# A two-layer spectral and graph convolution on one core: the first matrix unit loaded and split in four pieces, the small inputs as one later block

## Chip, cores and metric

The kernel runs on one core of a Trainium2 chip. The metric is the device time of one execution in microseconds (us). Three executions of the kernel before took 559.71 to 560.08 us, with a median of 560.0.

## What is computed

With `x` of 4096x128 and a matrix `adj` of 4096x4096, all in 32-bit floats:

```
coefs = exp(-evals * max(t, 1e-8))
x1    = layernorm(x + adj @ (coefs[:, None] * (adj.T @ x)))
d     = adj.sum(axis=1) ** -0.5            (0 where it would be infinite)
x2    = layernorm(x1 + (d[:, None] * adj * d[None, :]) @ x1 @ W.T + b)
```

The layernorms run over the 128 columns and have no weights. The matrix is read three times: once as it is (for `adj.T @ x`), twice transposed.

## The kernel before

The matrix is read in units of 128 partitions by 2048 floats (1 MB), 64 units to a pass and 192 in all. A unit of the first pass is half a tile of 128 rows of `adj`: unit 2t holds columns 0 to 2047 of tile t and unit 2t+1 the others, in rows that lie 16 KB apart in DRAM. A unit of the two other passes is a dense block of 1 MB in DRAM. Ten buffers `raw` hold what was loaded.

Each float is split in two so that TensorE can multiply nearly in full precision. ScalarE copies a unit to `high`, rounded to the short format (`split_high`, L215 in pass one, where it also sums the rows into `row_parts`, L218 later). VectorE subtracts it from `raw` and writes `low` (`split_low`, L515). The node values `x` are split in the same way, a group of four tiles (128x512) at a time, into `stat_high` (L229) and `stat_low` (L522). There are six `high` and five `low` buffers. TensorE takes three times four matmuls of 512 columns for each unit: `stat_low` by `high` (L347 in pass one), `stat_high` by `high` (L350) and `stat_high` by `low` (L354). In the later passes the same three stand at L385, L388 and L394. Pass one sums into all eight banks of PSUM, four for each half of the columns.

`load` on SP's queue issues one DMA for each unit, in order. From unit 10 on it waits until the unit ten places back was split (`low_ready`). `load_x(0)` stands ahead of unit 0 and brings the first four tiles of `x` (256 KB). Another 256 KB is loaded in front of units 2, 10, 18 and so on. `reload_x` brings `x` again as two DMAs of 1 MB near the end of pass two, for the residual (`add_residual`, L535).

ScalarE's queue opens with four small DMAs: `evals` (16 KB), `t` (one float to each of 128 partitions), `w_t` (64 KB) and `b` (the same 512 bytes to each partition). `t` and `evals` are used by VectorE behind unit 3 (L603, L605) and by ScalarE's exponential behind unit 4 (L279); its result `coefs` is first used at the end of pass one, and `w_t` and `b` in pass three. Every engine works through its list in the order written, and semaphores join the lists.

Of the kernel before, what the change touches and what calls it, by code (L numbers as in the profile page):

```python
# [5 lines left out]
def spectral_gcn_kernel(  # L6
# [3 lines left out]
    adj_t: bass.AP,  # L10
    evals: bass.AP,
    t: bass.AP,
    w_t: bass.AP,
    b: bass.AP,
    out: bass.AP,
):


# [11 lines left out]
    P = nc.NUM_PARTITIONS  # L30
    C = w_t.shape[0]
    N = adj.shape[0]
    TILES = N // P
    BANKS = 8
# [14 lines left out]
    NORMS = 2 * GROUPS  # L49
    EPS = 1e-5  # L50
    PAIRED = 3
    HALF = GROUP // 2
# [11 lines left out]
    with ctx:  # L64
        def sb(name, shape, dt=fp32):
            return ctx.enter_context(nc.sbuf_tensor(name, shape, dt))

        def sem(name):
            return ctx.enter_context(nc.semaphore(name))
# [9 lines left out]
        identity = sb("identity", [P, P])  # L79
        w_t_sb = sb("w_t_sb", [C, C])  # L80
        bias_row = sb("bias_row", [P, C])
        evals_sb = sb("evals_sb", [P, TILES])
        t_sb = sb("t_sb", [P, 1])
        t_eff = sb("t_eff", [P, 1])
        decay = sb("decay", [P, TILES])
        coefs = sb("coefs", [P, TILES])
        row_parts = sb("row_parts", [P, TILES, HALVES])
        row_sum = sb("row_sum", [P, TILES])
        row_zero = sb("row_zero", [P, TILES])
# [14 lines left out]

        x_loaded = [sem(f"x_loaded{g}") for g in range(GROUPS)]
        x_back = [sem(f"x_back{h}") for h in range(HALVES)]
        small_loaded = sem("small_loaded")
        weights_loaded = sem("weights_loaded")
        raw_loaded = [sem(f"raw_loaded{s}") for s in range(RAWS)]
# [31 lines left out]
        stored = sem("stored")  # L141

        block = ctx.enter_context(nc.Block())

        def tiles_of(g):
# [8 lines left out]
        @block.sync  # L154
        def _(sp):
            def load_x(g):
                cols = slice(g * GROUP * C, (g + 1) * GROUP * C)
                sp.dma_start(nodes[:, tiles_of(g), :], group_tiles(x[:, cols])).then_inc(x_loaded[g], 16)
# [12 lines left out]

            def reload_x(h):
                sp.wait_ge(stat_ready, GROUPS + (h + 1) * GROUPS // HALVES)
                rows = slice(h * TILES // HALVES, (h + 1) * TILES // HALVES)
                sp.dma_start(nodes[:, rows, :], x.rearrange("p (t c) -> p t c", t=TILES)[:, rows, :])\
                    .then_inc(x_back[h], 16)
# [24 lines left out]

        @block.scalar
        def _(act):
            act.dma_start(evals_sb[:, :], evals).then_inc(small_loaded, 16)
            act.dma_start(t_sb[:, :], t.partition_broadcast(P)).then_inc(small_loaded, 16)
            act.dma_start(w_t_sb[:, :], w_t).then_inc(weights_loaded, 16)
            act.dma_start(bias_row[:, :], b.partition_broadcast(P)).then_inc(weights_loaded, 16)

            def split_high(u):
                act.wait_ge(raw_loaded[u % RAWS], 16 * (u // RAWS + 1))  # L210
# [124 lines left out]
        @block.tensor  # L335
        def _(pe):
            def row_products(u):
                tile, h = divmod(u, HALVES)
# [108 lines left out]
            pe.wait_ge(constants_ready, 3)  # L447
            for u in range(PASS - HALVES):
                row_products(u)
# [18 lines left out]

            pe.wait_ge(weights_loaded, 32)
            for u in range(ends[0] + 1, UNITS - 1):  # L470
# [11 lines left out]
        def _(pool):  # L482
# [6 lines left out]

            pool.wait_ge(row_step, 4)  # L490
            pool.tensor_tensor(row_pow[:, :], row_safe[:, :], minus_half[:, :], ALU.pow).then_inc(row_pow_ready, 1)  # L491
# [11 lines left out]
        def _(dve):  # L503
            steps = [0]

            def step_done(instruction):
                instruction.then_inc(norm_step, 1)
                steps[0] += 1
                dve.wait_ge(norm_step, steps[0])

            def split_low(u):
# [114 lines left out]
            for u in range(PASS + 6, PASS + LAST + LOWS):  # L626
# [4 lines left out]
                if u == PASS + 2 * BANKS:  # L631
                    dve.wait_ge(high_ready, PASS)
                    dve.tensor_tensor(row_sum[:, :], row_parts[:, :, 0], row_parts[:, :, 1], ALU.add)\
                        .then_inc(row_step, 1)
                    dve.wait_ge(row_step, 1)
                    dve.tensor_scalar(row_zero[:, :], row_sum[:, :], 0.0, None, ALU.is_equal).then_inc(row_step, 1)
                    dve.tensor_scalar(row_keep[:, :], row_sum[:, :], 0.0, None, ALU.not_equal).then_inc(row_step, 1)
                    dve.wait_ge(row_step, 3)
                    dve.tensor_tensor(row_safe[:, :], row_sum[:, :], row_zero[:, :], ALU.add).then_inc(row_step, 1)  # L639
# [19 lines left out]
            dve.wait_ge(bank_read, 2 * BANKS)  # L659
            dve.wait_ge(weights_loaded, 32)  # L660
            for u in range(2 * PASS + LOWS, ends[0] + LOWS + 1):
# [76 lines left out]
```

## Time and profile before

| | |
|---|---|
| median of three executions | 560.0 us |
| the profiled execution, its own time | 559.82 us |
| its span, first to last instruction | 558.0 us |
| TensorE busy | 540.2 us (97%) |
| VectorE busy | 497.2 us (89%) |
| ScalarE busy | 434.4 us (78%) |
| read from and written to DRAM | 208.19 MB, mean 373 GB/s |
| mean granted TensorE clock | 0.995 of full speed |

PE is TensorE's matmul part and PEld its weight loads, DVE is VectorE, ACT ScalarE, POOL GpSimd. SPq and ACTq are the queues in which SP and ScalarE issue DMAs; the traffic of SP's DMAs is q1 and that of ScalarE's q10. The profiled execution lasted 1.8 us longer than its span.

### The profile page before, as it was taken

The numbers are of one execution on the slowest core, as the hardware profiler recorded it, in microseconds if no ns is written. First come the engines' busy times: TensorE is split into PE (matmuls) and PEld (weight loads), VectorE is DVE, ScalarE is ACT, GpSimd is POOL, SyncE is SP. The second block draws the span as 40 slices with busy tenths as digits, with TensorE's granted clock in tenths as the row PEclk, the third lists the DMA queues.
The fourth block names the chain that finished last, engine by engine and source line by source line (L and its number), as shares of the span: only waits on it lengthen the run. The fifth ranks groups of instructions, "written<-read, shape, count | busy, mean of one in ns | idle before, by whom it ended". The sixth has DMA issues, their size and how long they took to land.

```text
span 558.0 us, 6512 instructions
## 1 busy us (share of the span) xinstructions
PE 540.2 (97%) x2444; PEld 447.6 (80%) x2444; DVE 497.2 (89%) x459; ACT 434.4 (78%) x401; POOL 46.5 (8%) x25
## 2 busy tenths in 40 slices
PE   2999999999999999999999999999999999999994
PEld 2788888888888888888888888788888888888884
DVE  3889899899898799888888888998999999999996
ACT  4778778877877967777777677879888879888665
POOL 0000000000000000500000000221021020120243
PEclk9999999999999999999999999999999999999997
DMA  7999999999999999999999999988999999996012
GB/s 282 425 419 420 420 420 418 422 418 420 420 422 419 422 421 423 419 422 420 423 421 419 420 422 420 390 319 328 365 383 427 409 355 407 379 371 257 0 59 94
DMA packets 30991, 208.19 MB, mean 373 GB/s; under 512 B 3696, under 2 KB 4208, under 8 KB 6128
## 3 DMA queue, kind: packets, MB, share of 16 engines
q1 hardware_dynamic: 30384, 207.63, 91.4%
q8 instruction: 19, 0.31, 0.2%
q10 hardware_dynamic: 576, 0.15, 0.1%
q14 instruction: 12, 0.10, 0.1%
HBM read 205.67 MB, written 2.10 MB: 372 GB/s over the span
## 4 chain that ended last, share of the span: by engine, by line
PE 90%; DVE 3%; DMA 2%; ACT 1%; issue 1%; POOL 0%; SPq 0%; POOLq 0%; ACTq 0%; DVEq 0%
PE bank L394 20%; PE bank L385 20%; PE bank L388 20%; PE bank L354 10%; PE bank L350 10%; PE bank L347 10%; DMA raw<-in_adj_dram 2%; DVE low L515 1%; PE bank L436 1%; DVE stats L540 1%; DVE nodes L566 1%; PE bank L444 0%; ACT high L218 0%; POOL rstd L494 0%; ACT high L215 0%
## 5 line engine op out<-in xcount | busy, mean ns | idle before, releaser
L515 DVE TENSOR_TENSOR low<-raw,high 128x2048 fp32r<-128x2048 f32 x192 | 436.8, 2289 | 45.3 <-ACT high L215 19.8
L218 ACT ACTIVATE high<-raw 128x2048 fp32r<-128x2048 f32 x128 | 243.2, 1915 | 58.8 <-PE bank L394 57.2
L215 ACT ACTIVATE high<-raw 128x2048 fp32r<-128x2048 f32 x64 | 122.9, 1921 | 36.4 <-DMA raw<-in_adj_dram 36.4
L394 PE MATMUL bank<-low,stat_high 128*128 128x512 f32 x508 | 137.3, 392 | 0.0
L385 PE MATMUL bank<-high,stat_low 128*128 128x512 f32 x508 | 136.2, 390 | 0.0
L388 PE MATMUL bank<-high,stat_high 128*128 128x512 f32 x508 | 135.9, 389 | 0.0
L388 PEld LDWEIGHTS bank<-high,stat_high 128*128 128x128 f32 x508 | 95.4, 188 | 20.0
L385 PEld LDWEIGHTS bank<-high,stat_low 128*128 128x128 f32 x508 | 95.2, 188 | 19.7
L394 PEld LDWEIGHTS bank<-low,stat_high 128*128 128x128 f32 x508 | 94.3, 188 | 18.7
L347 PE MATMUL bank<-high,stat_low 128*128 128x512 f32 x248 | 67.4, 394 | 10.1 <-ACT high L215 10.1
L350 PE MATMUL bank<-high,stat_high 128*128 128x512 f32 x248 | 66.8, 392 | 0.0
L354 PE MATMUL bank<-low,stat_high 128*128 128x512 f32 x248 | 66.4, 390 | 0.2 <-DVE low L515 0.2
L347 PEld LDWEIGHTS bank<-high,stat_low 128*128 128x128 f32 x248 | 46.9, 190 | 20.2 <-issue 10.5
L494 POOL TENSOR_TENSOR rstd<-var_eps,minus_half 128x4 f32<-128x4 f32 x15 | 36.9, 2460 | 280.1 <-DVE var_eps L545 280.1
L350 PEld LDWEIGHTS bank<-high,stat_high 128*128 128x128 f32 x248 | 47.1, 190 | 9.9
L354 PEld LDWEIGHTS bank<-low,stat_high 128*128 128x128 f32 x248 | 46.5, 188 | 10.2 <-DVE low L515 0.6
L266 ACT ACTIVATE nodes<-nodes,shift,rstd 128x128 f32<-128x128 f32 x63 | 25.9, 483 | 4.8 <-DVE shift L549 3.6
L491 POOL TENSOR_TENSOR row_pow<-row_safe,minus_half 128x32 f32<-128x32 f32 x1 | 7.4, 7419 | 224.5 <-DVE row_safe L639 224.5
L243 ACT ACTIVATE evac<-bank 128x512 f32<-128x512 f32 x23 | 13.6, 595 | 14.5 <-PE bank L394 13.3
L256 ACT ACTIVATE scaled<-nodes,d_shift,d_rstd 128x128 f32<-128x128 f32 x32 | 13.1, 481 | 3.0 <-DVE d_shift L554 3.0
L522 DVE TENSOR_TENSOR stat_low<-nodes,stat_high 128x512 fp32r<-128x512 f32 x16 | 11.0, 685 | 4.9 <-ACT stat_high L229 4.9
L540 DVE BATCH_NORM_STATS2 stats<-nodes 128x6 f32<-128x128 f32 x64 | 13.9, 279 | 0.1
(53 smaller groups left out, 134.9 us busy)
## 6 DMA issues: line engine op xcount, KB each, us to landing
raw<-in_adj_t_dram SPq DMA_DIRECT2D x128, 1024.0 KB, 8.7
raw<-in_adj_dram SPq DMA_DIRECT2D x64, 1024.0 KB, 21.3
nodes<-in_x_dram SPq DMA_DIRECT2D x8, 256.0 KB, 21.2
nodes<-in_x_dram SPq DMA_DIRECT2D x2, 1024.0 KB, 9.9
out_dram<-nodes SPq DMA_DIRECT2D x7, 256.0 KB, 2.0
out_dram<-nodes SPq DMA_DIRECT2D x2, 128.0 KB, 1.8
w_t_sb<-in_w_t_dram ACTq DMA_DIRECT2D x1, 64.0 KB, 9.2
bias_row<-in_b_dram ACTq DMA_DIRECT2D x1, 64.0 KB, 10.6
```

What stands on the lines that cost most here:

```text
L215: act.activation(high[u % HIGHS][:, :], raw[u % RAWS][:, :], ACT.Copy, accum_out=row_parts[:, tile:tile + 1, h]).then_inc(high_ready, 1)
L218: act.activation(high[u % HIGHS][:, :], raw[u % RAWS][:, :], ACT.Copy).then_inc(high_ready, 1)
L266: last = act.activation(rows, rows, ACT.Identity, bias=shift[:, c, m:m + 1], scale=rstd[:, c, m:m + 1])
L347: pe.matmul(psum[h * HALF_BANKS + q][:, :], s_low, a_high[:, cols], start=(tile == 0), stop=False)
L350: pe.matmul(psum[h * HALF_BANKS + q][:, :], s_high, a_high[:, cols], start=False, stop=False)
L354: mm = pe.matmul(psum[h * HALF_BANKS + q][:, :], s_high, a_low[:, cols], start=False, stop=False)
L385: pe.matmul(psum[k][:, :], s_low[:, m, :], a_high[:, cols], start=(g == 0 and m == 0), stop=False)
L388: pe.matmul(psum[k][:, :], s_high[:, m, :], a_high[:, cols], start=False, stop=False)
L394: mm = pe.matmul(psum[k][:, :], s_high[:, m, :], a_low[:, cols], start=False, stop=(g == GROUPS - 1 and m == GROUP - 1))
L494: pool.tensor_tensor(rstd[:, c, :], var_eps[:, c, :], minus_half[:, 0:GROUP], ALU.pow)\
L515: dve.tensor_tensor(low[u % LOWS][:, :], raw[u % RAWS][:, :], high[u % HIGHS][:, :].bitcast(fp32), ALU.subtract).then_inc(low_ready, 1)
L540: last = dve.bn_stats(stats[:, c, m, :], nodes[:, g * GROUP + m, :])
```

## The change

The layout in DRAM changes. Every unit of pass one becomes 128 rows of 8 KB with 512 unused bytes after each row. `x` is laid out by groups, 128 rows of 2 KB for each, so that a reload has four pieces of 2 KB per partition instead of one of 8 KB. `evals`, `t`, `w_t` and `b` are put side by side as 128 rows of 1156 bytes, with `t` and `b` repeated in every row.

SP first issues unit 0 as four DMAs of 256 KB, one for each bank of columns, then unit 1, then tiles 1 to 3 of `x` (192 KB), then the rest. Later groups of `x` are loaded in front of units 4, 12, 20 and so on. The small block is one DMA in front of unit 40. ScalarE's queue opens with one DMA alone, tile 0 of `x` (64 KB, rows of 512 bytes).

The split of unit 0 and its matmuls go piece by piece, three matmuls for a bank before the next. The other tiles of `x` are split behind unit 1. The row sums of unit 0 come as four numbers, which two more VectorE instructions add in pass two. `t`, `evals` and the exponential move from units 3 and 4 to units 44 and 45.

```diff
             def load(u):
...
-                    tile, h = divmod(s, HALVES)
-                    source = adj[tile * P:(tile + 1) * P, h * UNIT:(h + 1) * UNIT]
+                    source = adj[s * P:(s + 1) * P, 0:UNIT]
...
-            load_x(0)
-            for u in range(UNITS):
-                if u < PASS and u % BANKS == 2 and u // BANKS + 1 < GROUPS:
+            for q in range(HALF_BANKS):
+                cols = slice(q * BANK, (q + 1) * BANK)
+                sp.dma_start(raw[0][:, cols], adj[0:P, cols]).then_inc(first_raw_loaded[q], 16)
+            load(1)
+            sp.dma_start(nodes[:, 1:GROUP, :], x[0:P, C:GROUP * C].rearrange("p (m c) -> p m c", m=GROUP - 1))\
+                .then_inc(x_loaded[0], 16)
+            for u in range(2, UNITS):
+                if u < PASS and u % BANKS == 4 and u // BANKS + 1 < GROUPS:
                     load_x(u // BANKS + 1)
+                if u == SMALL:
+                    sp.dma_start(small_sb[:, :], small).then_inc(small_loaded, 16)
...
         def _(act):
-            act.dma_start(evals_sb[:, :], evals).then_inc(small_loaded, 16)
-            act.dma_start(t_sb[:, :], t.partition_broadcast(P)).then_inc(small_loaded, 16)
-            act.dma_start(w_t_sb[:, :], w_t).then_inc(weights_loaded, 16)
-            act.dma_start(bias_row[:, :], b.partition_broadcast(P)).then_inc(weights_loaded, 16)
+            act.dma_start(nodes[:, 0, :], x[0:P, 0:C]).then_inc(first_x_loaded, 16)
+
+            def first_high(q):
+                cols = slice(q * BANK, (q + 1) * BANK)
+                act.wait_ge(first_raw_loaded[q], 16)
+                act.activation(high[0][:, cols], raw[0][:, cols], ACT.Copy, accum_out=first_parts[:, q:q + 1])\
+                    .then_inc(high_ready if q == HALF_BANKS - 1 else first_high_ready, 1)
...
-            stat_high_part(0)
-            for u in range(PASS):
+            act.wait_ge(first_x_loaded, 16)
+            act.activation(stat_high[0][:, 0, :], nodes[:, 0, :], ACT.Copy).then_inc(first_stat_high, 1)
+            for q in range(HALF_BANKS):
+                first_high(q)
+            split_high(1)
+            act.wait_ge(x_loaded[0], 16)
+            act.activation(stat_high[0][:, 1:GROUP, :], nodes[:, 1:GROUP, :], ACT.Copy).then_inc(stat_high_ready, 1)
+            for u in range(2, PASS):
                 split_high(u)
-                if u == 4:
+                if u == SMALL + 5:
...
+            def first_products():
+                s_high, s_low = stat_high[0][:, 0, :], stat_low[0][:, 0, :]
+                for q in range(HALF_BANKS):
+                    cols = slice(q * BANK, (q + 1) * BANK)
+                    if q == HALF_BANKS - 1:
+                        pe.wait_ge(high_ready, 1)
+                    else:
+                        pe.wait_ge(first_high_ready, q + 1)
+                    pe.matmul(psum[q][:, :], s_high, high[0][:, cols], start=True, stop=False)
+                    if q == 0:
+                        pe.wait_ge(first_stat_ready, 1)
+                    pe.matmul(psum[q][:, :], s_low, high[0][:, cols], start=False, stop=False)
+                    if q == HALF_BANKS - 1:
+                        pe.wait_ge(low_ready, 1)
+                    else:
+                        pe.wait_ge(first_low_ready, q + 1)
+                    mm = pe.matmul(psum[q][:, :], s_high, low[0][:, cols], start=False, stop=False)
+                mm.then_inc(products_done, 1)
...
+            def first_low(q):
+                cols = slice(q * BANK, (q + 1) * BANK)
...
+                dve.tensor_tensor(low[0][:, cols], raw[0][:, cols], high[0][:, cols].bitcast(fp32), ALU.subtract)\
+                    .then_inc(low_ready if q == HALF_BANKS - 1 else first_low_ready, 1)
...
-            stat_low_part(0)
-            for u in range(PASS):
+            dve.wait_ge(first_stat_high, 1)
+            dve.tensor_tensor(stat_low[0][:, 0, :], nodes[:, 0, :], stat_high[0][:, 0, :].bitcast(fp32),
+                              ALU.subtract).then_inc(first_stat_ready, 1)
+            for q in range(HALF_BANKS):
+                first_low(q)
+            split_low(1)
+            dve.wait_ge(stat_high_ready, 1)
+            dve.tensor_tensor(stat_low[0][:, 1:GROUP, :], nodes[:, 1:GROUP, :],
+                              stat_high[0][:, 1:GROUP, :].bitcast(fp32), ALU.subtract).then_inc(stat_ready, 1)
+            for u in range(2, PASS):
                 split_low(u)
-                if u == 3:
-                    dve.wait_ge(small_loaded, 32)
+                if u == SMALL + 4:
+                    dve.wait_ge(small_loaded, 16)
...
+    unit, gap = group * bank, partitions
+    rows = _np.zeros((n // unit * n, unit + gap), adj.dtype)
+    rows[:, :unit] = adj.reshape(tiles, partitions, n // unit, unit).transpose(0, 2, 1, 3).reshape(-1, unit)
```

## Rows read from the trace of the kernel before

**Rows 1.** The page: shares of the chain that ended last, by engine.

```profile
PE 90%; DVE 3%; DMA 2%; ACT 1%; issue 1%; POOL 0%; SPq 0%; POOLq 0%; ACTq 0%; DVEq 0%
```

**Rows 2.** The chain in order of time to 25 us: start, us, what.

```profile
2.58 12.47 DMA raw<-in_adj_dram
...
15.08 2.01 ACT high L215 x2
...
17.11 2.30 DVE low L515
...
19.46 1.19 PE bank L354 x4
20.65 0.92 PE bank L347 x4
...
23.38 0.91 PE bank L347 x4
```

**Rows 3.** Timeline to 20 us: start, us, engine, line, operation, [idle before it, releaser].

```profile
4.27 0.63 ACT L229 ACTIVATE stat_high<-nodes 128x512 fp32r<-128x512 f32 x1 [0.37 <-DMA nodes<-in_x_dram]
...
8.00 1.91 ACT L215 ACTIVATE high<-raw 128x2048 fp32r<-128x2048 f32 x1 [3.10 <-DMA raw<-in_adj_dram]
...
10.14 2.04 PE L347 MATMUL bank<-high,stat_low 128*128 128x512 f32 x4 [10.14 <-ACT high L215]
10.70 1.91 ACT L215 ACTIVATE high<-raw 128x2048 fp32r<-128x2048 f32 x1 [0.70 <-DMA raw<-in_adj_dram]
...
13.44 1.09 PE L354 MATMUL bank<-low,stat_high 128*128 128x512 f32 x4
...
19.46 0.76 PEld L354 LDWEIGHTS bank<-low,stat_high 128*128 128x128 f32 x4 [0.59 <-DVE low L515]
```

**Rows 4.** DMA view, 4.5 to 7.2 us: packets of the stretch, and q10's.

```profile
DMA packets 160, 0.61 MB, mean 225 GB/s; under 512 B 86, under 2 KB 86, under 8 KB 86
...
q10 hardware_dynamic: 79, 0.00, 1.3%
```

**Rows 5.** DMA view, 7.2 to 9.7 us.

```profile
DMA packets 263, 1.03 MB, mean 410 GB/s; under 512 B 48, under 2 KB 143, under 8 KB 144
```

**Rows 6.** DMA view, 9.7 to 11.5 us.

```profile
DMA packets 344, 0.53 MB, mean 297 GB/s; under 512 B 47, under 2 KB 195, under 8 KB 319
```

**Rows 7.** DMA view, 30 to 32 us.

```profile
DMA packets 219, 0.83 MB, mean 417 GB/s; under 512 B 28, under 2 KB 28, under 8 KB 147
```

**Rows 8.** DMA issues by line: size of each, us from issue to landing.

```profile
w_t_sb<-in_w_t_dram ACTq DMA_DIRECT2D x1, 64.0 KB, 9.2
bias_row<-in_b_dram ACTq DMA_DIRECT2D x1, 64.0 KB, 10.6
evals_sb<-in_evals_dram ACTq DMA_DIRECT2D x1, 16.0 KB, 3.7
t_sb<-in_t_dram ACTq DMA_DIRECT2D x1, 0.5 KB, 7.1
```

**Rows 9.** ScalarE's timeline: units 3, 4, 9, 10 and 66, and the first bank.

```profile
17.56 1.92 ACT L215 ACTIVATE high<-raw 128x2048 fp32r<-128x2048 f32 x1 [0.48 <-DMA raw<-in_adj_dram]
20.05 1.93 ACT L215 ACTIVATE high<-raw 128x2048 fp32r<-128x2048 f32 x1 [0.49 <-DMA raw<-in_adj_dram]
...
32.49 1.92 ACT L215 ACTIVATE high<-raw 128x2048 fp32r<-128x2048 f32 x1 [0.48 <-DMA raw<-in_adj_dram]
35.65 1.92 ACT L215 ACTIVATE high<-raw 128x2048 fp32r<-128x2048 f32 x1 [1.15 <-DMA raw<-in_adj_dram]
...
178.92 1.92 ACT L218 ACTIVATE high<-raw 128x2048 fp32r<-128x2048 f32 x1 [0.56 <-DMA raw<-in_adj_t_dram]
181.86 1.96 ACT L243 ACTIVATE evac<-bank 128x512 f32<-128x512 f32 x3 [1.02 <-PE bank L369]
```

**Rows 10.** The page: VectorE's split of four tiles, busy and mean ns of one.

```profile
L522 DVE TENSOR_TENSOR stat_low<-nodes,stat_high 128x512 fp32r<-128x512 f32 x16 | 11.0, 685 | 4.9 <-ACT stat_high L229 4.9
```

**Rows 11.** VectorE's timeline in pass two.

```profile
231.18 2.29 DVE L515 TENSOR_TENSOR low<-raw,high 128x2048 fp32r<-128x2048 f32 x1 [0.43 <-PE bank L394]
```

More of the change, by code:

```diff
@@ L10, in spectral_gcn_kernel @@
     adj_t: bass.AP,
[L11 to L14, printed above, removed]
+    small: bass.AP,
     out: bass.AP,
@@ L30, in spectral_gcn_kernel @@
     P = nc.NUM_PARTITIONS
-    C = w_t.shape[0]
-    N = adj.shape[0]
-    TILES = N // P
+    C = P
+    TILES = small.shape[1] - 2 * C - 1
+    N = TILES * P
     BANKS = 8
@@ L50, in spectral_gcn_kernel @@
     EPS = 1e-5
+    SMALL = 5 * BANKS
     PAIRED = 3
@@ L79, in spectral_gcn_kernel @@
         identity = sb("identity", [P, P])
[L80 to L83, printed above, removed]
+        small_sb = sb("small_sb", [P, TILES + 1 + 2 * C])
         t_eff = sb("t_eff", [P, 1])
@@ L87, in spectral_gcn_kernel @@
         row_parts = sb("row_parts", [P, TILES, HALVES])
+        first_parts = sb("first_parts", [P, HALF_BANKS])
+        first_pairs = sb("first_pairs", [P, HALVES])
         row_sum = sb("row_sum", [P, TILES])
@@ L105, in spectral_gcn_kernel @@
         x_loaded = [sem(f"x_loaded{g}") for g in range(GROUPS)]
+        first_x_loaded = sem("first_x_loaded")
+        first_raw_loaded = [sem(f"first_raw_loaded{q}") for q in range(HALF_BANKS)]
+        first_stat_high = sem("first_stat_high")
+        first_stat_ready = sem("first_stat_ready")
+        first_high_ready = sem("first_high_ready")
+        first_low_ready = sem("first_low_ready")
         x_back = [sem(f"x_back{h}") for h in range(HALVES)]
         small_loaded = sem("small_loaded")
-        weights_loaded = sem("weights_loaded")
         raw_loaded = [sem(f"raw_loaded{s}") for s in range(RAWS)]
@@ L141, in spectral_gcn_kernel, with load_count @@
         stored = sem("stored")
+        evals_sb = small_sb[:, 0:TILES]
+        t_sb = small_sb[:, TILES:TILES + 1]
+        w_t_sb = small_sb[:, TILES + 1:TILES + 1 + C]
+        bias_row = small_sb[:, TILES + 1 + C:TILES + 1 + 2 * C]
         block = ctx.enter_context(nc.Block())
+        def load_count(u):
+            return 16 * (u // RAWS + (u % RAWS != 0))
         def tiles_of(g):
@@ L156, in load_x @@
             def load_x(g):
[L157 to L158 removed]
+                sp.dma_start(nodes[:, tiles_of(g), :], group_tiles(x[g * P:(g + 1) * P, :])).then_inc(x_loaded[g], 16)
             def load(u):
@@ L173, in reload_x @@
                 sp.wait_ge(stat_ready, GROUPS + (h + 1) * GROUPS // HALVES)
-                rows = slice(h * TILES // HALVES, (h + 1) * TILES // HALVES)
-                sp.dma_start(nodes[:, rows, :], x.rearrange("p (t c) -> p t c", t=TILES)[:, rows, :])\
-                    .then_inc(x_back[h], 16)
-            load_x(0)
-            for u in range(UNITS):
-                if u < PASS and u % BANKS == 2 and u // BANKS + 1 < GROUPS:
+                groups = slice(h * GROUPS // HALVES, (h + 1) * GROUPS // HALVES)
+                sp.dma_start(nodes.rearrange("p (g m) c -> p g (m c)", g=GROUPS)[:, groups, :],
+                             x.rearrange("(g p) n -> p g n", p=P)[:, groups, :]).then_inc(x_back[h], 16)
+            for q in range(HALF_BANKS):
[6 more added lines that the diff above has]
+                if u < PASS and u % BANKS == 4 and u // BANKS + 1 < GROUPS:
                     load_x(u // BANKS + 1)
+                if u == SMALL:
+                    sp.dma_start(small_sb[:, :], small).then_inc(small_loaded, 16)
                 if u == PASS + LAST:
@@ L447, in _ @@
             pe.wait_ge(constants_ready, 3)
-            for u in range(PASS - HALVES):
+            first_products()
+            for u in range(1, PASS - HALVES):
                 row_products(u)
@@ L467, in _ @@
                 bank_products(u)
-            pe.wait_ge(weights_loaded, 32)
+            pe.wait_ge(small_loaded, 16)
             for u in range(ends[0] + 1, UNITS - 1):
@@ L488, in _ @@
                 .then_inc(constants_ready, 1)
-            pool.wait_ge(row_step, 4)
+            pool.wait_ge(row_step, 6)
             pool.tensor_tensor(row_pow[:, :], row_safe[:, :], minus_half[:, :], ALU.pow).then_inc(row_pow_ready, 1)
@@ L509, in step_done @@
                 dve.wait_ge(norm_step, steps[0])
+            def first_low(q):
+                cols = slice(q * BANK, (q + 1) * BANK)
+                if q == HALF_BANKS - 1:
+                    dve.wait_ge(high_ready, 1)
+                else:
+                    dve.wait_ge(first_high_ready, q + 1)
+                dve.tensor_tensor(low[0][:, cols], raw[0][:, cols], high[0][:, cols].bitcast(fp32), ALU.subtract)\
+                    .then_inc(low_ready if q == HALF_BANKS - 1 else first_low_ready, 1)
             def split_low(u):
@@ L632, in _ @@
                     dve.wait_ge(high_ready, PASS)
+                    dve.tensor_tensor(first_pairs[:, :], first_parts[:, 0:HALVES], first_parts[:, HALVES:HALF_BANKS],
+                                      ALU.add).then_inc(row_step, 1)
+                    dve.wait_ge(row_step, 1)
+                    dve.tensor_tensor(row_parts[:, 0, 0:1], first_pairs[:, 0:1], first_pairs[:, 1:2], ALU.add)\
+                        .then_inc(row_step, 1)
+                    dve.wait_ge(row_step, 2)
                     dve.tensor_tensor(row_sum[:, :], row_parts[:, :, 0], row_parts[:, :, 1], ALU.add)\
                         .then_inc(row_step, 1)
-                    dve.wait_ge(row_step, 1)
+                    dve.wait_ge(row_step, 3)
                     dve.tensor_scalar(row_zero[:, :], row_sum[:, :], 0.0, None, ALU.is_equal).then_inc(row_step, 1)
                     dve.tensor_scalar(row_keep[:, :], row_sum[:, :], 0.0, None, ALU.not_equal).then_inc(row_step, 1)
-                    dve.wait_ge(row_step, 3)
+                    dve.wait_ge(row_step, 5)
                     dve.tensor_tensor(row_safe[:, :], row_sum[:, :], row_zero[:, :], ALU.add).then_inc(row_step, 1)
@@ L659, in _ @@
             dve.wait_ge(bank_read, 2 * BANKS)
-            dve.wait_ge(weights_loaded, 32)
+            dve.wait_ge(small_loaded, 16)
             for u in range(2 * PASS + LOWS, ends[0] + LOWS + 1):
@@ L716 @@
     tiles, group = n // partitions, bank // partitions
+    unit, gap = group * bank, partitions
+    rows = _np.zeros((n // unit * n, unit + gap), adj.dtype)
+    rows[:, :unit] = adj.reshape(tiles, partitions, n // unit, unit).transpose(0, 2, 1, 3).reshape(-1, unit)
     laid_out = {
-        "x": x.reshape(tiles, partitions, c).transpose(1, 0, 2).reshape(partitions, tiles * c),
-        "adj": adj,
+        "x": x.reshape(tiles // group, group, partitions, c).transpose(0, 2, 1, 3).reshape(-1, group * c),
+        "adj": rows,
         "adj_t": adj.T.reshape(n // bank, group, partitions, n // bank, bank).transpose(0, 3, 2, 1, 4)
         .reshape(-1, group * bank),
-        "evals": _np.asarray(inputs["L0_gnn_evals"]).reshape(tiles, partitions).T,
-        "t": _np.asarray(inputs["L0_gnn_t"]),
-        "w_t": _np.asarray(inputs["L1_gnn_W"]).T,
-        "b": _np.asarray(inputs["L1_gnn_b"]),
+        "small": _np.concatenate([
+            _np.asarray(inputs["L0_gnn_evals"]).reshape(tiles, partitions).T,
+            _np.broadcast_to(_np.asarray(inputs["L0_gnn_t"]).reshape(1, 1), (partitions, 1)),
+            _np.asarray(inputs["L1_gnn_W"]).T,
+            _np.broadcast_to(_np.asarray(inputs["L1_gnn_b"]).reshape(1, c), (partitions, c)),
+        ], axis=1),
     }
```

2 lines of the change are left out of this document (1 added, 1 removed).

## The prediction, made before the changed kernel ran

> **What bounds the kernel now.** I read the page first. TensorE is 90% of the chain that ended last and DMA 2% [rows 1]. A change to such a kernel pays where TensorE waits, so I went to the chain in order of time, at its start [rows 2]. Until 15.08 us the chain is the DMA that brings unit 2. Then come ScalarE's split, VectorE's, and the last four matmuls of unit 2 at 19.46. From 20.65 on, the first matmuls of unit 3, the chain is TensorE alone, one unit each 2.72 us: 0.91 for four matmuls, three times, and 20.65 to 23.38 is one unit. At that rate three units are 8.2 us of work, so 12.5 us of the 20.65 are start-up. That is the place where this change can pay, and what sets its end is the landing of unit 2.
>
> The timeline fills in what came before [rows 3]. The first `x` has landed by 4.27, unit 0 by 8.00, unit 1 by 10.70, unit 2 by 15.08. TensorE starts at 10.14, spaces its first matmuls 0.41 us apart (eight of them from 10.14 to 13.44), and 0.23 later on (0.92 for four). The page's granted clock does not show this start, so I go by the spacing.
>
> Behind unit 2 SP's loads form a full stream: unit 3 at 17.56 and unit 4 at 20.05, so 2.49 us for 1 MB. Unit 10 with 256 KB of `x` ahead of it comes 3.16 after unit 9, so those 256 KB cost 0.67 [rows 9]. From unit 4 to unit 66 (178.92) are 62 units and seven such loads, 158.9 us, so 2.49 a unit all along. The stream thus needs 2.49 + 0.67/8 = 2.57 us per unit, TensorE 2.72. The loads gain 0.15 us per unit, and ScalarE still waits for DMA at unit 66 while TensorE no longer does.
>
> **How tight the units behind unit 2 are.** For unit 2, 2.03 us pass from landing to the start of `low` (15.08 to 17.11), 2.30 for `low` and 0.05 to TensorE's start, 4.38 in all [rows 2]. TensorE wants `low` 1.81 (two times four matmuls) after it begins a unit, so a unit must land 2.57 us ahead of its first matmul. Unit 3 did so with 0.5 to spare (20.65 - 17.56 - 2.57), unit 4 with 0.75 (23.37 - 20.05 - 2.57), unit 10 with 1.5 (39.7 - 35.65 - 2.57).
>
> **The change: bytes ahead of unit 2.** Before: 256 KB of `x`, unit 0, unit 1, 256 KB of `x`, plus 144 KB in ScalarE's queue. After: 64 KB, unit 0, unit 1, 192 KB, and nothing else. That is 256 KB less of `x` and 144 KB less of small inputs; at 0.67 per 256 KB this is 0.67 + 0.38 = 1.05 us. For unit 4 and later the `x` moves back ahead of them and only the 0.38 stay. This is the sure part.
>
> **The change: the holes in the start-up stream.** The small inputs share the sixteen DMA engines with the units. From 4.5 to 7.2 us the engines moved 225 GB/s and q10 had 79 packets of nearly no bytes [rows 4]: that is `t`, issued at 1.17, which took 7.1 us to land [rows 8], all of unit 0's transfer. From 7.2 to 9.7, with `w_t` beside unit 1, the rate was 410 [rows 5]. From 9.7 to 11.5, with `b` beside it and the second `x`, 297 [rows 6]. Against 417 [rows 7] the two holes are (417 - 225) x 2.7 = 518 KB and (417 - 297) x 1.8 = 216 KB, or 1.24 and 0.52 us. The change takes both causes away if the causes are `t` and `b`. What speaks for it is that the first hole ends about when `t` lands, and that unit 1, in rows of the same distance, ran at full rate. Against it, unit 0 is also the first large transfer, and an engine may start slowly whatever the other queue does. The ends are 0 and 1.76 us. I take the upper one for the holes, since the row nearest in kind (unit 1, with only the larger packets of `w_t` beside it) ran full.
>
> The Trainium skill (DMA: Bandwidth & Descriptors, Specifications) says that below 512 bytes an engine reads, modifies and writes. By it `evals` in 128 bytes and `t` in 4 are the costly ones and `w_t` and `b` not. The trace agrees for `t` and `w_t` [rows 4, 5] and not for `b` [rows 6]; by the rule alone the second hole would stay, 0.5 us less gain.
>
> **The change: landing times.** In place of the first `x` (256 KB with 2 KB rows and the 16 KB of `evals` beside it, landed at 4.27 [rows 3]) stand the first piece, of the same shape, and 64 KB beside it. I let both land at 4.3 to 4.4, as `evals` did (0.74 + 3.7, [rows 8]). The next three pieces follow at 0.67 at most: 4.95, 5.6, 6.25. Unit 1 is at 8.75, the other `x` at 9.25, unit 2 at 11.75, unit 3 at 14.25. Then with 0.67 for `x` unit 4 is at 17.4, and units 5 to 8 are at 19.9, 22.4, 24.9 and 27.35. Unit 2 is 3.3 us earlier than 15.08, unit 4 2.65 earlier than 20.05. Pieces with 2 KB rows could be slower than units: 30 to 32 us, with 119 such packets, ran at 417 [rows 7], while 9.7 to 11.5 ran at 297 [rows 6]. By the latter three pieces lose 0.8 us; I take the former, since nothing shares the engines.
>
> The Trainium skill has a rule that speaks against pieces (DMA: Bandwidth & Descriptors, Bandwidth: batch DMAs to 1 MiB and more, since a DMA alone has a fixed cost near 2.0 us). If each of the four paid it in turn, unit 0 would end 6 us later. The trace shows DMAs queued behind each other and 256 KB of `x` in the stream at 0.67 us [rows 9], so I give this no weight in the sum.
>
> **The change: the engines at the start.** ScalarE stood ready 0.37 before the first `x` landed, behind four issues of its own [rows 3]; now there is one. Its cost by width is 0.63 for 512 columns and 1.91 for 2048 [rows 3], so 0.85 ns a column and 0.30 for tile 0. VectorE's is 0.685 [rows 10] and 2.30 [rows 2], so 0.28 for tile 0 and 0.55 for three tiles. ScalarE: tile 0 from 4.4 to 4.75, then four pieces of 0.63 + 0.12 for the sum (2.03 less 1.91) to 7.75. Unit 0 costs it 3.0 instead of 2.0, but it would wait for unit 1 until 8.75 anyway, so 1.0 of cover is left. TensorE starts at 5.6 instead of 10.14. With eight matmuls at 0.41, four at 0.23 and short waits it ends unit 0 at about 10.0, ahead of unit 1's `high` (8.75 + 2.03 = 10.8). So the slow first matmuls, 8 x 0.18 = 1.5 us, no longer lie on the path.
>
> Unit 1: `high` 10.8, `low` 13.1. Then ScalarE splits three tiles of `x` (0.55, to 11.35, before unit 2 lands at 11.75), and so does VectorE (to 13.65, before unit 2's `high` at 13.8). Unit 2: `high` 13.8, `low` 16.1, and its last matmuls take 1.19 as before [rows 2], so unit 3 begins at 17.35. Before it was 20.65: 3.3 us gained, the whole of unit 2's earlier landing.
>
> Can the next units follow? Unit 4 has `low` at 17.4 + 4.38 = 21.8 and TensorE asks at 17.35 + 2.72 + 1.81 = 21.9. Unit 5: 24.3 against 24.6. Unit 6, behind the split of the next `x` on ScalarE: 26.85 against 27.3. Unit 7, behind the same on VectorE (0.69): 29.8 against 30.0. After that the spare time grows by 0.15 a unit. It is 0.1 at unit 4 and 0.2 at unit 7, so a small lateness costs; I take 0.2 off for that: 3.1 us. It is also near the most there is, since from there VectorE and the stream set the pace.
>
> **Moved work that costs nothing.** The small block in front of unit 40 is 148 KB, 0.38 us of the stream; TensorE reaches unit 40 at 20.65 + 37 x 2.72 = 121 and unit 40 lands near 20.05 + 36 x 2.49 + 4 x 0.67 = 112.4, so some 6 us are to spare. Behind it in SP's queue stand units 40 on, all loaded that far ahead. Without cover it would cost 0.38. The exponential sits behind unit 45 with the same one unit between VectorE and ScalarE as before; 0.4 us of waiting at most, with units in hand. At the end of pass one ScalarE splits unit 66 as it lands, from 178.92 to 180.84, and reads the first bank at 181.86, after 1.02 of idling [rows 9]. TensorE comes 3.1 earlier, unit 66 2.65 - 0.38 = 2.27 earlier, so 0.2 is left: no wait. The two extra VectorE instructions add numbers of 128x2 and 128x1. The nearest row is the 0.28 of 128 columns worked out above, so 0.6 at most, and VectorE idles 0.43 a unit in pass two [rows 11]: hidden within two units. `x` reloaded in 2 KB rows moves the same bytes, and the stream of 30 to 32 us shows such rows at full rate [rows 7]. If it cost a tenth more it would be 0.25 us of a stream that is ahead. All that follows hangs on TensorE and moves as a whole.
>
> **Sum.** 559.8 - 3.1 = 556.7 for an execution like the profiled one, which lay 0.2 under the median of 560.0; against the median I forecast 556.9 us.
>
> **The rivals.** (1) The first hole is the engines' own start and stays. Unit 2 lands at 13.0, the gain is 2.0: 558.0. It fits the rows just as well except that nothing in them names such a start. (2) Only the bytes count, or the pieces lose what the second hole returns: unit 2 lands at 14.05, the gain is 1.0, 559.0, not told from no change. (3) Slower: the new layout of pass one lowers the rate of the whole stream. The stream has 2.57 of 2.72 us, so from 6% on DMA becomes the bound of pass one. At 360 GB/s instead of 417, 14% less, a unit and its share of `x` take 2.98, and 60 units lose 0.26 each, 15.6 us; less the gain this is 573. Against it, the stream keeps 2.49 a unit through strided and, at units 64 to 66, dense rows [rows 9], so layout does not show. The Trainium skill (DMA: Bandwidth & Descriptors, Latency and other measured facts) says of row pitches of large powers of two that a pad of 192 bytes did not help and one of 4 KiB did; at 16 KB the rate here is full, so the gap of 512 bytes has nothing to mend and the sum is the same with or without it. (4) TensorE, with gaps of 0.5 to 1 us around units 0 to 2, keeps the spacing of 0.41 longer. Units 1 and 2 would take 4.9 us each, unit 3 would begin near 21, and little is gained: 560. Against it, a gap of 0.59 left it at 0.23 before ([rows 3], 19.46, and 0.92 for the next four [rows 2]).
>
> **How the numbers follow.** Forecast 0.50, rival 1 0.22, rival 2 0.12, rival 3 0.05, rival 4 0.06, other 0.05. A measurement of this kernel tells 0.2%, that is 1.1 us, from no change. The forecast and rival 1 are beyond that, rival 2 is mostly within. Faster 0.80, same 0.12, slower 0.08. The range goes from 556.0 (the sum with a landing 0.4 better and the runs' own spread) to 559.1, which takes in rivals 1 and 2.
>
> **What would show it.** In the profile after: the first piece at ScalarE near 4.7, unit 1 near 8.8, unit 2 near 11.8, and unit 3's first matmul (L347's successor) near 17.5, with TensorE unbroken behind it. The DMA rate from 4.5 to 11.5 should be over 400 GB/s. It would be wrong if that rate stays near 225 in the stretch of the pieces (rivals 1 and 2), if ScalarE's waits in pass one become longer than 0.5 for each unit (rival 3), or if TensorE's spacing at 15 us is 0.41 (rival 4).

## The result: 2.2 us faster, where 3.1 were forecast

The changed kernel took 557.63 us (median of six executions, 557.48 to 558.34) against 559.86 beside it. The ratio is 0.9961, with a 95% interval of 0.9949 to 0.9973. Timed again beside the experiments below it took 558.19 against 560.09, 0.9969 (0.9957 to 0.9980). The forecast was 556.9 in a range of 556.0 to 559.1: the side and the range hold, the gain was 2.2 and 1.9 instead of 3.1.

The page after, for the chain by engine, which answers to [rows 1]:

```profile
PE 90%; DVE 5%; DMA 1%; ACT 1%; issue 1%; POOL 0%; SPq 0%; POOLq 0%; DVEq 0%; ACTq 0%
```

The chain in order of time, after, answers to [rows 2] (start, us, what; L396, L399 and L403 are the old L347, L350 and L354):

```profile
2.58 7.67 DMA raw<-in_adj_dram
10.28 2.01 ACT high L239 x2
12.32 2.30 DVE low L574
14.66 1.20 PE bank L403 x4
...
17.68 1.20 PE bank L403 x4
18.87 0.92 PE bank L396 x4
...
23.43 1.10 PE bank L403 x4
24.53 0.92 PE bank L396 x4
```

The landing at the head of the chain is now that of unit 1. Unit 3 begins at 18.87, 1.8 earlier than before and 1.5 later than the 17.35 worked out. Unit 4 waits a little for its `low` (1.10 instead of 0.91), after which unit 5 begins 1.6 earlier than before. The other 0.3 of the 1.9 us between the two spans arise in the last 35 us; before, VectorE stood there for 0.28 us in front of a split with nothing in the profile to hold it.

ScalarE's timeline after, which answers to [rows 3, 9]:

```profile
4.58 0.31 ACT L299 ACTIVATE stat_high<-nodes 128x128 fp32r<-128x128 f32 x1 [2.13 <-DMA nodes<-in_x_dram]
4.80 0.61 ACT L230 ACTIVATE high<-raw 128x512 fp32r<-128x512 f32 x1
...
7.53 0.63 ACT L230 ACTIVATE high<-raw 128x512 fp32r<-128x512 f32 x1 [0.80 <-DMA raw<-in_adj_dram]
...
10.28 1.91 ACT L239 ACTIVATE high<-raw 128x2048 fp32r<-128x2048 f32 x1 [2.02 <-DMA raw<-in_adj_dram]
...
13.27 1.92 ACT L239 ACTIVATE high<-raw 128x2048 fp32r<-128x2048 f32 x1 [0.58 <-DMA raw<-in_adj_dram]
...
15.78 1.92 ACT L239 ACTIVATE high<-raw 128x2048 fp32r<-128x2048 f32 x1 [0.50 <-DMA raw<-in_adj_dram]
...
18.93 1.92 ACT L239 ACTIVATE high<-raw 128x2048 fp32r<-128x2048 f32 x1 [1.15 <-DMA raw<-in_adj_dram]
```

The first piece came as forecast (4.80 against 4.75). The fourth is at 7.53 instead of 6.25, and from there each landing is 1.5 late: unit 1 at 10.28 for 8.75, unit 2 at 13.27 for 11.75, unit 3 at 15.78 for 14.25, unit 4 at 18.93 for 17.4. So all that is missing was lost before unit 1 had landed, while the pieces came in. The DMA view shows it, in the stretch of [rows 4], 4.5 to 7.2 us:

```profile
DMA packets 278, 0.83 MB, mean 308 GB/s; under 512 B 31, under 2 KB 31, under 8 KB 225
...
q1 hardware_dynamic: 278, 0.83, 103.6%
```

The engines are no longer idle: q1 fills their time (103.6% by the view's count), and yet 308 GB/s come out of it, not 417. The stretch holds the pieces and the head of unit 1 together, here and in the table below.

### The profile page after: what moved, and what is told of

Same layout as the page of the kernel before. It is cut to its first block, busy times and chain, and to the rows that moved or that the text cites. A ratio compares the mean times of both kernels' runs of the same rounds, so it can differ in the third digit from the quotient of the medians.

```text
span 556.1 us, 6526 instructions
## 1 busy us (share of the span) xinstructions
PE 541.6 (97%) x2444; PEld 447.9 (81%) x2444; DVE 497.7 (90%) x465; ACT 434.7 (78%) x408; POOL 46.5 (8%) x25
## 4 chain that ended last, share of the span: by engine, by line
PE 90%; DVE 5%; DMA 1%; ACT 1%; issue 1%; POOL 0%; SPq 0%; POOLq 0%; DVEq 0%; ACTq 0%
PE bank L443 19%; PE bank L434 19%; PE bank L437 19%; PE bank L403 10%; PE bank L399 10%; PE bank L396 10%; DVE low L574 2%; DMA raw<-in_adj_dram 1%; PE bank L485 1%; DVE stats L599 1%; DVE nodes L625 1%; DVE moments L602 0%; POOL rstd L544 0%; ACT high L239 0%; PE bank L418 0%
## 5 line engine op out<-in xcount | busy, mean ns | idle before, releaser
L396 PE MATMUL bank<-high,stat_low 128*128 128x512 f32 x244 | 65.4, 390 | 1.6 <-ACT high L239 1.6
L403 PE MATMUL bank<-low,stat_high 128*128 128x512 f32 x244 | 65.7, 391 | 0.2 <-DVE low L574 0.2
L399 PE MATMUL bank<-high,stat_high 128*128 128x512 f32 x244 | 65.3, 389 | 0.0
L544 POOL TENSOR_TENSOR rstd<-var_eps,minus_half 128x4 f32<-128x4 f32 x15 | 38.9, 2592 | 279.3 <-DVE var_eps L604 279.3
L396 PEld LDWEIGHTS bank<-high,stat_low 128*128 128x128 f32 x244 | 45.7, 188 | 11.6 <-ACT high L239 2.1
L403 PEld LDWEIGHTS bank<-low,stat_high 128*128 128x128 f32 x244 | 45.6, 188 | 10.7 <-DVE low L574 1.3
L399 PEld LDWEIGHTS bank<-high,stat_high 128*128 128x128 f32 x244 | 45.8, 188 | 9.6
L541 POOL TENSOR_TENSOR row_pow<-row_safe,minus_half 128x32 f32<-128x32 f32 x1 | 5.4, 5442 | 223.4 <-DVE row_safe L712 223.4
L239 ACT ACTIVATION_READ_ACCUMULATOR high<-raw 128x1 f32 x63 | 11.5, 183 | 0.0
```

Of the source, the lines that this page charges most:

```text
L396: pe.matmul(psum[h * HALF_BANKS + q][:, :], s_low, a_high[:, cols], start=(tile == 0), stop=False)
L399: pe.matmul(psum[h * HALF_BANKS + q][:, :], s_high, a_high[:, cols], start=False, stop=False)
L403: mm = pe.matmul(psum[h * HALF_BANKS + q][:, :], s_high, a_low[:, cols], start=False, stop=False)
L544: pool.tensor_tensor(rstd[:, c, :], var_eps[:, c, :], minus_half[:, 0:GROUP], ALU.pow)\
```

## The experiments

Theory A when they began: the pieces' small packets are slow at the start. Theory B: the start is slow whatever is loaded. Two questions stood beside it: what the small inputs had cost, and whether the gap in the rows does anything. The number in brackets behind a kernel's name is its job: what has the same number was timed together, on one chip, beside the same runs of the kernel before. The landings and rates come from one profiled execution of each.

| kernel | us, median (executions) | ratio to before | unit 1, unit 2 at ScalarE | 4.5 to 7.2 us, GB/s |
|---|---|---|---|---|
| changed, again (job 1) | 558.19 (6) | 0.9969 (0.9957 to 0.9980) | 9.96, 12.98 | 299 |
| unit 0 in one DMA (1) | 556.96 (5) | 0.9947 (0.9933 to 0.9961) | 9.15, 11.78 | 409 |
| small DMAs back (1) | 559.15 (11) | 0.9983 (0.9975 to 0.9992) | 11.56, 14.55 | 206 |
| before, small inputs moved alone (1) | 558.54 (9) | 0.9975 (0.9966 to 0.9985) | 9.71, 13.25 | 419 |
| no gap (2) | 558.00 (5) | 0.9967 (0.9954 to 0.9979) | 9.91, 12.87 | 308 |
| pieces dense in DRAM (2) | 556.90 (5) | 0.9948 (0.9935 to 0.9960) | 8.64, 11.65 | 398 |
| unit 0 in two DMAs (2) | 556.60 (5) | 0.9944 (0.9931 to 0.9958) | 9.12, 12.08 | 387 |
| many identity matmuls (2) | 559.09 (11) | 0.9987 (0.9978 to 0.9996) | 9.99, 12.99 | 316 |
| `t` alone back (3) | 558.28 (6) | 0.9968 (0.9956 to 0.9980) | 10.01, 12.97 | 305 |
| rows as before, 16 KB apart (3) | 556.82 (5) | 0.9947 (0.9933 to 0.9961) | 8.94, 12.00 | 425 |
| fewer identity matmuls (3) | 557.88 (5) | 0.9963 (0.9951 to 0.9976) | 9.99, 12.98 | 308 |
| dense pieces and identity matmuls (3) | 557.15 (5) | 0.9946 (0.9933 to 0.9958) | 9.56, 12.53 | 384 |

**The changed kernel again.**

> The changed kernel once more, timed beside the experiments on one chip, so that they can be compared with it. Both theories: 557.6 us, 2.2 us under the kernel before; in the profile unit 1 lands at 10.3 us, unit 2 at 13.3, unit 3's first matmul comes near 18.8.

Units 1 to 4 land 0.3 us earlier than in the first profile and the first piece 0.6 earlier (4.21). But the profiled execution was the slowest of the six (559.39), and the windows (us, busy us by engine, PEclk, DMA share, GB/s) show why:

```profile
9.00:11.00 2.00, 0.53 (x2) 0.19 (x1) 0.00 (x0) 1.04 (x1) 0.00 (x0) 1.00 1.03 428
11.00:13.00 2.00, 0.98 (x2) 0.84 (x3) 1.00 (x1) 1.40 (x4) 0.00 (x0) 0.57 1.04 438
13.00:15.00 2.00, 2.00 (x6) 1.59 (x5) 1.76 (x2) 1.99 (x2) 0.00 (x0) 0.50 0.99 407
15.00:17.00 2.00, 2.00 (x6) 1.54 (x6) 1.98 (x1) 1.55 (x1) 0.00 (x0) 0.50 1.06 441
17.00:19.00 2.00, 2.00 (x8) 1.60 (x7) 1.82 (x2) 0.84 (x3) 0.00 (x0) 0.72 0.98 410
```

TensorE had done unit 0 by 9.5 and stood idle for 2.5 us until unit 1's `high` at 12.0. The granted clock fell to 0.50, 1.2 GHz, and unit 1 took 5.3 us and unit 2 3.2, against 3.4 and 3.0 in the first profile. Unit 3 began at 20.6, as in the kernel before: the start gained nothing in this execution (the cost of rival 4 of the prediction). The idle stretch was longer than the first profile's 1.6 us because unit 0's matmuls began 0.6 earlier and came to the closer spacing sooner.

**Unit 0 in one DMA.**

```diff
-            for q in range(HALF_BANKS):
-                cols = slice(q * BANK, (q + 1) * BANK)
-                sp.dma_start(raw[0][:, cols], adj[0:P, cols]).then_inc(first_raw_loaded[q], 16)
+            sp.dma_start(raw[0][:, :], adj[0:P, 0:UNIT]).then_inc(first_raw_loaded[0], 16)
...
-                act.wait_ge(first_raw_loaded[q], 16)
+                act.wait_ge(first_raw_loaded[0], 16)
```

> The changed kernel with unit 0 loaded by one DMA of 1 MB (rows of 8 KB) in place of four of 256 KB; splits and matmuls still go by pieces. Theory A, the pieces with their 2 KB packets are what is slow at the start (unit 1 landed at 10.3 instead of the predicted 8.75): unit 1 lands at 9.2 or earlier, unit 2 at 12.2 or earlier, and the time falls by 0.5 to 1.0 us against the changed kernel, since unit 0's split, begun at 7, ends before 9.7. Theory B, the DMA engines start slowly whatever they carry: unit 1 lands at 10.3 as before, unit 2 at 13.3, and the time is the same or up to 0.5 us longer.

Theory A. The rate is 409 where it was 299, and unit 2 lands at 11.78, which is the prediction's 11.75. It gains 1.2 us on the changed kernel, and its slowest execution (557.52) is faster than the other's fastest (557.75), although TensorE starts at 7.56 instead of 5.06. Its 9.15 for unit 1 is no landing: ScalarE came to it without waiting. Unit 2 is a landing:

```profile
11.78 1.92 ACT L237 ACTIVATE high<-raw 128x2048 fp32r<-128x2048 f32 x1 [0.22 <-DMA raw<-in_adj_dram]
```

**Pieces dense in DRAM.** The same four DMAs with the same 2 KB packets, from rows that follow each other.

```diff
-                sp.dma_start(raw[0][:, cols], adj[0:P, cols]).then_inc(first_raw_loaded[q], 16)
+                sp.dma_start(raw[0][:, cols], adj_first[q * P:(q + 1) * P, :]).then_inc(first_raw_loaded[q], 16)
...
+        "adj_first": adj[:partitions, :unit].reshape(partitions, group, bank).transpose(1, 0, 2).reshape(-1, bank),
```

> The changed kernel with each of unit 0's four pieces lying densely in DRAM (128 rows of 2 KB, one behind the other) instead of 2 KB out of every 8.5 KB. The whole-unit run showed that the four pieces cost 1.5 us at the start. If the small packets cost that, the pieces stay as slow: piece 4 at 7.5 us and unit 1 at 10.0 to 10.3, the same time. If it is the stride of their addresses, piece 4 is at 6.3, unit 1 near 8.8 and 1 us or more is gained.

Theory A falls in its first form. The packets are as small and the fourth piece is at 5.93, unit 1 at 8.64:

```profile
5.93 0.63 ACT L231 ACTIVATE high<-raw 128x512 fp32r<-128x512 f32 x1
...
8.64 1.91 ACT L240 ACTIVATE high<-raw 128x2048 fp32r<-128x2048 f32 x1 [1.99 <-DMA raw<-in_adj_dram]
```

What was slow is the way the pieces' rows are spread over DRAM. The other kernel with dense pieces (the last row of the table) has its fourth piece as early, at 5.88, but unit 1 only at 9.56; what held up unit 1 there stays open.

**No gap**, and **the rows of the kernel before**:

```diff
-    unit, gap = group * bank, partitions
+    unit, gap = group * bank, 0
```

> The changed kernel with the units of pass one packed without the 512 bytes between rows. If the gap does nothing (as the prediction had it): landings of unit 1, 2 and 3 within 0.4 us of the changed kernel's, 2.49 us a unit in the stream, the same time. If the gap speeds the start or the stream: unit 1 later than 10.3 or more than 2.49 a unit, and a loss over 0.5 us.

```diff
-                    source = adj[s * P:(s + 1) * P, 0:UNIT]
+                    tile, h = divmod(s, HALVES)
+                    source = adj[tile * P:(tile + 1) * P, h * UNIT:(h + 1) * UNIT]
...
-        "adj": rows,
+        "adj": adj,
```

> The changed kernel with pass one's units as they lay before, half rows of 8 KB that are 16 KB apart, instead of rows of 8 KB with 512 bytes between. The dense pieces showed that the spread of the pieces' 2 KB over DRAM is what cost 1.4 us. If any spread does it: unit 1 lands at 10 to 10.4 and the time is that of the changed kernel. If a 16 KB distance is worse than 8.5 KB, unit 1 is later than 10.7 and 0.5 us or more are lost, and then the new rows are worth that much. The stream behind keeps 2.49 us a unit either way.

Without the gap nothing changes (558.00). With the rows where they were, the pieces run at full rate. Unit 1 in this kernel, and its DMA view from 4.5 to 7.2 us:

```profile
8.94 1.91 ACT L240 ACTIVATE high<-raw 128x2048 fp32r<-128x2048 f32 x1 [1.75 <-DMA raw<-in_adj_dram]
...
DMA packets 346, 1.15 MB, mean 425 GB/s; under 512 B 35, under 2 KB 35, under 8 KB 263
```

Four of its five executions took 556.65 to 557.12 (the fifth 558.62). So 2 KB rows that stand 8 or 8.5 KB apart are slow, and those 16 KB apart or side by side are not. The new rows of the change cost it about 1.2 us; neither of the two answers that had been written down was right. Rows of 4 KB and 8 KB at the same 8.5 KB distance are not slow either (the runs with two DMAs and with one), so it takes both, the short row and the distance. Why 8 KB is the bad distance stays open: only these four were tried, and a distance other than these would tell. The Trainium skill (DMA: Bandwidth & Descriptors, Latency and other measured facts) reports copies with row pitches from 512 KiB up, at powers of two, as slow, and a pad of 4 KiB or a contiguous layout as the cure. The dense layout was fast here too (398 GB/s). That a longer distance is slower is not what these runs show: 16 KB, a power of two, gave 425 GB/s and 8.5 KB, which is none, 299 to 308.

**Unit 0 in two DMAs**, of 4 KB rows.

```diff
-            for q in range(HALF_BANKS):
-                cols = slice(q * BANK, (q + 1) * BANK)
+            for q in range(0, HALF_BANKS, 2):
+                cols = slice(q * BANK, (q + 2) * BANK)
...
-                act.wait_ge(first_raw_loaded[q], 16)
+                act.wait_ge(first_raw_loaded[q - q % 2], 16)
```

> The changed kernel with unit 0 in two DMAs of 512 KB (rows of 4 KB) instead of four. If the packets' size sets the cost (2 KB: 1.5 us, 8 KB: none), 4 KB cost about half: unit 1 lands at 9.4 to 9.6, 0.5 to 0.8 earlier, and the time falls by as much or by more where it also keeps the clock up. If each DMA has a fixed cost in turn, half of it stays too (two of four), so the two are not told apart by this run; if neither matters, unit 1 stays at 10.0 to 10.3.

Unit 1 at 9.12, and the lowest median of all: 556.60, five executions within 556.55 to 557.10. The intervals do not tell it from the other four kernels at 556.8 to 557.2. TensorE begins at 6.08 and goes on to unit 1 (11.17) within 0.1 us of ending unit 0.

**The small inputs.** All four put back into the changed kernel, then all four moved in the kernel before (the diffs show two of them):

```diff
+            act.dma_start(spare[:, 0:TILES], small[:, 0:TILES]).then_inc(spare_loaded, 16)
+            act.dma_start(spare[:, TILES:TILES + 1], small[0:1, TILES:TILES + 1].partition_broadcast(P))\
+                .then_inc(spare_loaded, 16)
...
```

> The changed kernel with the four small DMAs back in ScalarE's queue, behind tile 0 of x, as extra loads into a buffer that nobody reads. Theory A, the small packets and above all those of t hold up the engines at the start: unit 1 lands 1.2 us or more later than 10.3, and 1.2 to 1.8 us are lost. Theory B, only their bytes count: 0.3 to 0.4 us later, and 0.4 us are lost.

```diff
-            act.dma_start(evals_sb[:, :], evals).then_inc(small_loaded, 16)
-            act.dma_start(t_sb[:, :], t.partition_broadcast(P)).then_inc(small_loaded, 16)
...
+                if u == 40:
+                    sp.dma_start(evals_sb[:, :], evals).then_inc(small_loaded, 16)
+                    sp.dma_start(t_sb[:, :], t.partition_broadcast(P)).then_inc(small_loaded, 16)
...
```

> The kernel before with one part of the change: the four small DMAs are issued by SP in front of unit 40 and t, evals and the exponential are used behind units 44 and 45; all else as before. Theory A, the two holes come from t and b: unit 2 lands at 12.9 to 13.2 instead of 15.1 and 1.8 to 2 us are gained. Theory B, the holes are the engines' own start: unit 2 lands at 14.7 and 0.4 us are gained.

Put back, they move unit 1 from 9.96 to 11.56 and cost 1.0 us, less than the 1.2 to 1.8 expected. Some of that need not be their transfers: TensorE stood idle for 2.4 us ahead of unit 1 in this profile too, and the clock fell again:

```profile
15.00:17.00 2.00, 2.00 (x6) 1.51 (x6) 1.77 (x3) 1.55 (x2) 0.00 (x0) 0.50 1.05 422
```

Taken out of the kernel before, both holes of [rows 4, 6] close: 419 GB/s from 4.5 to 7.2, 403 from 9.7 to 11.5, though only 346 between them, where 410 had been. Unit 2 lands at 13.25 and 1.55 us are gained with this edit alone. The gain falls short of the 1.8 expected because TensorE, which begins at 9.37 and makes its first matmuls 0.43 apart, is now busy without a break through units 0 to 3 and sets the start itself.

> The changed kernel with one small DMA back in ScalarE's queue behind tile 0 of x: one float of t sent to each of 128 partitions, into a buffer that nobody reads (512 bytes in all). All four together had moved unit 1 from 10.0 to 11.6 us and cost 1.0 us. If the 4-byte packets of t are what holds the engines up: unit 1 lands at 11.0 to 11.5 and 0.8 to 1.0 us are lost against 558.2 or 557.6. If b, w_t and evals do it by their bytes or their repeated source row: unit 1 stays at 9.9 to 10.4 and nothing is lost.

`t` alone costs nothing that shows at the end: unit 1 at 10.01 and 558.28 us. The trace does show a dip while its packets pass, 189 GB/s from 4.5 to 5.5 us where three profiles without it have 225 to 342, but that stretch is slow for the pieces' sake anyway. So `t` alone is not what moved unit 1 by 1.6 us; that is the work of the four together or of another of them, and which one was not tried apart. The Trainium skill (DMA: Bandwidth & Descriptors, Specifications) has an engine read, modify and write below 512 bytes. The 4-byte packets of `t` fall under it and cost nothing here; those of `evals`, 128 bytes each, fall under it too and were not tried alone.

**TensorE kept busy.**

```diff
+            def keep_warm(count):
+                for _ in range(count):
+                    pe.matmul(psum[BANKS - 1][:, 0:P], identity[:, :], identity[:, :], start=True, stop=True)
...
+            keep_warm(16)
             first_products()
+            keep_warm(20)
```

> The changed kernel with TensorE kept busy by matmuls of the identity, whose result nobody reads: 16 ahead of unit 0 and 20 between units 0 and 1. In one of the two profiled executions of the changed kernel the granted clock was 0.50 from 13 to 17 us, after TensorE had stood idle for 2.5 us ahead of unit 1, and the span was 1.5 us longer; in the other it was 1.00 after 1.6 us of idling. If that fall is what differs between the runs: granted clock 1.00 throughout, unit 0's matmuls 0.23 us apart, unit 3 begins at 18.9 or earlier, and the median is 0.5 to 1.5 us under the changed kernel's in the same job (558.2). If the clock costs nothing: the same time.

> The changed kernel with fewer unread matmuls of the identity than in the run before, where they took 0.22 us each and held up unit 1 to 14.5: 8 ahead of unit 0 and 9 between units 0 and 1, so that they end by 5.1 and 11.2 us. If the fall of the granted clock after TensorE's idling is what spread the changed kernel's runs: clock 1.00 through 11 to 19 us, unit 3 begins at 18.6 to 18.9, median 557.4 to 557.8 and no run above 558.2. If not: a median of 558.2 as in the other jobs, or a spread as wide.

> Dense pieces of unit 0 together with unread matmuls of the identity, 7 ahead of unit 0 and 10 between units 0 and 1. Unit 2 lands at 11.7 as with dense pieces alone and sets unit 3's start at 17.3, so the best executions do not change (556.4). If the clock explains that kernel's slower ones (557.3): median 556.4 to 556.6. If the spread has another cause: median 556.9 as with dense pieces alone.

The first count was too high: the identity matmuls themselves ended at 14.5 and the kernel lost time. It shows one thing besides: unit 0's matmuls stood 0.23 us apart, but for the first, where they stand 0.43 apart in the changed kernel at the same granted clock of 1.00. With 8 and 9 the window 11 to 13 shows

```profile
11.00:13.00 2.00, 1.50 (x9) 1.16 (x9) 0.97 (x1) 1.43 (x4) 0.00 (x0) 1.00 1.01 426
```

and the clock stays at 1.00, 2.4 GHz, through 19 us. The median is 557.88 with runs from 557.77 to 558.57, within the changed kernel's own 557.5 to 559.4. So idling accounts for the slowest execution, and probably for more of the slow ones. Of 17 executions of the changed kernel (job 1), of the one without the gap and of the one with `t`, the five with a mean clock of 0.994 or less took 558.2 to 559.4 us, the six with 0.997 or more 557.5 to 558.2. Where the clock fell is known of the profiled ones only. It does not account for the whole spread: with identity matmuls no mean clock is below 0.995, and yet one execution took 558.57 at 0.999. In the profile of this run unit 7 landed at 27.62, 1.5 us late, with the clock up, so single late transfers are another part of it. With dense pieces the identity matmuls bring nothing either (557.15 against 556.90). The Trainium skill (TensorE: Matmul & The Clock Gate, Part 1: The HAM clock gate) has the clock fall after idling. The profiles agree: it fell in the two where TensorE had stood idle for 2.4 and 2.5 us ahead of unit 1 (all four small DMAs back; the changed kernel again), and stayed at 1.00 in the three with 1.6 to 1.7 us (the changed kernel, no gap, `t` alone).

## Why the forecast held, and which step missed

- **The number.** The range held because it took in rivals 1 and 2. The sum itself was 0.7 us too low, and 1.3 by the second timing.
- **The place.** Right. All of the start-up gain is the earlier landing of the first units, and TensorE's stream behind unit 5 is as before.
- **Bytes and small inputs.** The holes do come from the small inputs: taken alone they give 1.55 us. The single cause named for the first hole, `t`, is not borne out: alone it moved no landing. Nor do the prediction's two workings meet: 15.08 less 1.05 for bytes and 1.76 for holes is 12.3 for unit 2, and its landing times, worked out piece by piece, say 11.75. The second was the better guide, with 11.65 to 12.08 in the four kernels that load unit 0 at or near full rate (not counting the last row of the table).
- **The pieces.** This step failed: "The next three pieces follow at 0.67 at most", with the price of a steady row [rows 7]. They took 2.7 us for three (4.80 to 7.53) as ScalarE saw them and unit 1 came 1.5 late. The price of 2 KB packets was not wrong; they run at 398 GB/s when dense and 425 when 16 KB apart. What failed is "layout does not show" under rival 3. It was read from 8 KB rows alone, and for them it holds: one DMA of unit 0 in the new rows ran at 409. Rows 7 had 2 KB packets 16 KB apart, so they could not speak for 2 KB packets 8.5 KB apart. Of the missing 1.5 us at unit 2's landing, 1.0 to 1.3 came back with the old rows (12.00 against 12.98 and 13.27).
- **Which rival came closest.** The size is rival 1's, 2.0 us, but by rival 2's mechanism: the pieces lose part of what the small inputs return. The engines' own slow start is not it, since three kernels had over 400 GB/s in that stretch.
- **TensorE at the start.** It began at 5.65 (5.6) and ended unit 0 at 10.7 (10.0), since ten of its matmuls came 0.43 apart, not eight. That it idles ahead of unit 1 was given a chance of 0.06 to matter (rival 4); with unit 1 late the gap grew to 1.6 and 2.5 us, and in one profile of two it cost the whole gain of the start. It came by another way than the rival's: a clock that fell, not a first spacing that lasted.
- **The spare time of units 3 to 7.** One wait of 0.19 at unit 4, where 0.2 had been taken off.
- **Moved work.** Hidden, as forecast: the exponential waits 0.2 for VectorE, the two extra VectorE instructions take 0.15 and 0.16, and no wait on the small block or on the reloaded `x` shows.

By the medians the parts are: small inputs moved alone 1.5 us; the rest of the change with the old rows 1.7 more (558.54 to 556.82, in different jobs); the new rows take 1.2 to 1.4 back. The intervals are about 0.7 us wide on each side, so that last figure rests as much on the landings (9.96 and 10.28 against 8.94) as on the times.

## What to carry over

Take the price of a transfer from a row with the same packet size and the same distance between rows; with only one of the two matched the rate was off by a quarter here. At the start of this kernel the small loads in another queue cost more than their bytes (1.5 us came back, of which the bytes are 0.4 at the rate of the stream), so anything not needed for the first result is worth moving behind it. And when a start is made earlier in one place, look at the idle stretch that opens on TensorE behind it, since its clock may fall there.

## What was not expected of the hardware

- The stretch with four loads of 128 rows of 2 KB, and the head of the next load behind them, ran at 299 to 308 GB/s with rows 8 or 8.5 KB apart, at 398 when dense and at 425 when 16 KB apart, with the engines' share at 96 to 107% each time.
- One float sent to 128 partitions (128 packets of 4 bytes) beside the first loads moved no landing; with `evals`, `w_t` and `b` beside it the rate fell from 299 to 206 GB/s.
- TensorE idle for 2.5 us ahead of unit 1 was followed by a granted clock of 0.50 until about 18 us, and unit 3 began at 20.6 us instead of 18.9.
- The first ten or so matmuls of unit 0 stood 0.43 us apart and later ones 0.23, with a granted clock of 1.00 in the profile all along; behind matmuls begun at 1.6 us (the first count) they stood at 0.23.
